# Weight scaling, loads and warm-up rearranged ahead of the loop, and some GpSimd work given to VectorE behind it, in a fused cross-attention and feed-forward kernel

## The edit

Ahead of the loop: the scaling of the feed-forward weights (`scale_gu`, `scale_d`) goes from DVE to POOL with the same operations; the transfers of `down_w`, `down_s` and `bout` are issued on ACT's queue in place of SP's; the 32 warm-up matmuls read a float16 identity in place of a float32 one; `set_t` stands before `set_a`; the leading lists of all engines are ordered anew. The loop's orders are the same. Behind the loop: DVE takes six of POOL's `p_lo` parts (`r_lo`: 0b and 3b of pair 30; 3a, 1b, 3b and 1a of pair 31) and the three steps of the sum of heads of batch b of pair 31 (`r_sum`), and all trailing lists are ordered anew. The diff cut to its core (the lists in part only):

```diff
 PE_BEFORE = script("""
-    set_a.0/n6 set_t.0/n2 set_b.0/n2 k:b.0/f3 k:a.0/f0 mx:1b.0/w12 mx:0a.0/w21 mx:0b.0/w03 ffn:3.0/n0 mt:b.0/n1
...
+    set_t.0/n6 set_a.0/n2 set_b.0/n0 k:b.0/f2 k:a.0/h1 mx:1b.0/w03 mx:0a.0/w21 mx:0b.0/w03 ffn:3.0/n1 g:b.0/f1
...
-    load_kvo.0 load_gate.0 xn.0 xn.1 x_hi.0 c_hi.0 x_hi.1 wout_t.0 c_hi.1 ones:0.0 ones:1.0 k_hi:b.0 k_hi:a.0 c_hi.2 xn.2
...
+    load_kvo.0 xn.0 c_hi.0 x_hi.0 xn.1 x_hi.1 wout_t.0 load_gate.0 c_hi.1 ones:1.0 xn.2 k_hi:b.0 k_hi:a.0
+    load_down.0 c_hi.2 ones:0.0 ffn_hi:3.0 x_hi.2 max_row:b.0 g_hi:b.0 ffn_hi:0.0 max_row:a.0 c_hi.3 k_hi:b.1
...
-    ones:3.0 ones:2.0 stats.0 mean.0 stats.1 eps.0 mean.1 eps.1 nmr.0 nmr.1 split_a.0 scale_gu.0 stats.2 mean.2
-    eps.2 split_b.0 nmr.2 k_lo:b.0 max:3b.0 max:2b.0 k_lo:a.0 max:1a.0 max:0b.0 max:1b.0 max:0a.0 ffn_lo:3.0
...
-    scale_d.0 max:1a.1 max:0a.1 max:0b.1 stats.4 max:1b.1 mean.4 g_lo:b.1 max:3a.1 ffn_lo:4.0 max:2a.1 eps.4
...
+    ones:2.0 ones:3.0 stats.0 stats.1 mean.0 eps.0 mean.1 nmr.0 eps.1 nmr.1 stats.2 mean.2 eps.2 stats.3 nmr.2
+    mean.3 eps.3 split_a.0 split_b.0 k_lo:b.0 k_lo:a.0 max:3b.0 max:2b.0 max:1a.0 max:0b.0 max:1b.0 max:0a.0
...
-    rstd.0 rstd.1 c_lo.0 x_lo.0 x_lo.1 c_lo.1 rstd.2 c_lo.2 rstd.3 p_lo:2a.0 p_lo:3a.0 p_lo:1b.0 x_lo.2 p_lo:0b.0
...
+    rstd.0 rstd.1 c_lo.0 x_lo.0 rstd.2 x_lo.1 c_lo.1 scale_gu.0 rstd.3 scale_d.0 p_lo:2a.0 p_lo:3a.0 p_lo:0b.0
...
-    load_q.0 load_x.0 load_x.1 load_c.0 load_c.1 load_up.0 load_pair.0 load_x.2 load_x.3 move.0 load_c.2 move.1
-    move_lo:b.0 move_hi:a.0 load_x.4 load_c.3 load_down.0 move_hi:b.0 move_lo:a.0 move_hi:a.1 move_lo:b.1
...
+    load_c.0 load_x.0 load_x.1 load_pair.0 load_q.0 load_up.0 load_x.2 load_x.3 load_c.1 move.0 load_x.4 load_c.2
+    move.1 move_hi:b.0 move_hi:a.0 load_pair.1 load_c.3 move_lo:b.0 move_lo:a.0 move_hi:a.1 move_lo:b.1
...
+    rsum:1b.29 norm:1b.29 max:1b.31 g_lo:b.31 finish.27 xt_lo.28 max:0b.31 x2.29 r_lo:0b.30 max:3a.31 max:2a.31
+    gate:1.28 stats2.29 up:1.28 mean2.29 h_lo:1.28 rsum:1a.30 eps2.29 norm:1a.30 r_lo:3b.30 gate:0.28 rsum:0b.30
+    nmr2.29 up:0.28 norm:0b.30 rsum:0a.30 norm:0a.30 r_lo:3a.31 rsum:1b.30 norm:1b.30 h_lo:0.28 r_lo:1b.31
+    g_lo:a.31 finish.28 xt_lo.29 r_lo:3b.31 x2.30 stats2.30 gate:1.29 mean2.30 rsum:1a.31 eps2.30 up:1.29
+    norm:1a.31 nmr2.30 r_lo:1a.31 h_lo:1.29 gate:0.29 rsum:0b.31 up:0.29 norm:0b.31 rsum:0a.31 h_lo:0.29
+    norm:0a.31 rsum:1b.31 norm:1b.31 r_sum:0b.31 r_sum:1b.31 r_sum:2b.31 xt_lo.30 finish.29 x2.31 stats2.31
+    mean2.31 eps2.31 gate:1.30 nmr2.31 up:1.30 xt_lo.31 gate:0.30 h_lo:1.30 up:0.30 h_lo:0.30 gate:0.31 gate:1.31
+    up:1.31 up:0.31 finish.30 h_lo:1.31 h_lo:0.31 finish.31
 """)
...
-    p_lo:3b.28 p_lo:3a.29 rstd2.27 sum:0a.28 p_lo:2a.29 sum:1a.28 sum:2a.28 c_lo.31 sum:0b.28 sum:1b.28 p_lo:0b.29
-    sum:2b.28 x_lo.31 p_lo:1a.29 p_lo:1b.29 rstd2.28 p_lo:2b.29 p_lo:0a.29 p_lo:3b.29 p_lo:2a.30 sum:0a.29
-    sum:1a.29 sum:2a.29 p_lo:3a.30 p_lo:1b.30 sum:0b.29 sum:1b.29 sum:2b.29 p_lo:0b.30 p_lo:1a.30 p_lo:3b.30
-    p_lo:0a.30 rstd2.29 p_lo:2b.30 p_lo:3a.31 p_lo:2a.31 sum:0a.30 sum:0b.30 sum:1a.30 sum:1b.30 sum:2a.30
-    p_lo:3b.31 sum:2b.30 p_lo:1b.31 p_lo:1a.31 p_lo:0b.31 p_lo:0a.31 p_lo:2b.31 rstd2.30 sum:0a.31 sum:1a.31
-    sum:0b.31 sum:1b.31 sum:2a.31 sum:2b.31 rstd2.31
+    p_lo:3b.28 p_lo:2a.29 c_lo.31 sum:0a.28 rstd2.27 sum:1a.28 p_lo:3a.29 sum:0b.28 sum:2a.28 sum:1b.28 sum:2b.28
+    p_lo:0b.29 p_lo:1b.29 x_lo.31 p_lo:3b.29 p_lo:0a.29 rstd2.28 p_lo:1a.29 p_lo:2b.29 p_lo:3a.30 sum:0a.29
+    sum:1a.29 sum:2a.29 p_lo:1a.30 sum:0b.29 sum:1b.29 sum:2b.29 p_lo:2a.30 p_lo:1b.30 p_lo:2b.30 p_lo:0a.30
+    rstd2.29 sum:0a.30 sum:1a.30 sum:2a.30 sum:0b.30 sum:1b.30 sum:2b.30 p_lo:2a.31 p_lo:0a.31 rstd2.30 p_lo:0b.31
+    p_lo:2b.31 sum:0a.31 sum:1a.31 sum:2a.31 rstd2.31
...
+        TAKEN = {"p_lo": "r_lo", "sum": "r_sum"}
+
+        def taker(kind, e, k):
+
+            taken = isinstance(e.g, int) and (TAKEN[kind], k, whose(e), 2 * e.g + period(e)) in DONE
+            return TAKEN[kind] if taken else kind
...
-                pe.wait_ge(done["p_lo"], count("p_lo", e, final("p_lo", e, (2 * hg, 2 * hg + 1))))
+                pool_parts = [u for u in (2 * hg, 2 * hg + 1) if taker("p_lo", e, u) == "p_lo"]
+                if pool_parts:
+                    pe.wait_ge(done["p_lo"], count("p_lo", e, final("p_lo", e, pool_parts)))
+                for u in (2 * hg, 2 * hg + 1):
+                    if u not in pool_parts:
+                        pe.wait_ge(done["r_lo"], count("r_lo", e, u))
...
-            pe.wait_ge(const_done, 1)
+            pe.wait_ge(const_done, 2)
             for _ in range(WARM):
-                mm(bank(0)[:, 0:WARM_N], ident[:], ident[:, 0:WARM_N], start=True, stop=True)
+                mm(bank(0)[:, 0:WARM_N], ident16[:], ident16[:, 0:WARM_N], start=True, stop=True)
             pe.wait_ge(memset_done, 2)
...
+            def load_down(e, k):
+                down = down_w.rearrange("(k p) i -> p k i", p=P)
+                act.dma_start(down_raw[:, :, 0:INTER], down).then_inc(ld_d, 16)
+                act.dma_start(down_raw[:, :, INTER:INTER + TAIL], down[:, :, FT * P:INTER]).then_inc(ld_d, 16)
+                act.dma_start(ds_col[:], down_s.rearrange("(k p) -> p k", p=P),
...
+            def p_rest_taken(e, u):
+                dve.wait_ge(done["p_hi"], count("p_hi", e, u))
+                row = lambda v: v.rearrange("p h n -> p (h n)")
+                V.tensor_tensor(row(p_lo[:, e.off % 2, u]), row(p_f[:, e.off % 2, u]), row(p_hi[:, e.off % 2, u]),
+                                ALU.subtract).then_inc(done["r_lo"], 1)
+
+            def head_sum_taken(e, part):
+                own = heads[:, e.off % 2]
+                if part == 0:
+                    dve.wait_ge(done["norm"], count("norm", e, final("norm", e, range(2))))
+                    o, a, b = own[:, :, 0:4], own[:, :, 0:4], own[:, :, 4:8]
+                elif part == 1:
+                    dve.wait_ge(done["r_sum"], count("r_sum", e, 0))
+                    o, a, b = own[:, :, 0:2], own[:, :, 0:2], own[:, :, 2:4]
+                else:
+                    dve.wait_ge(done["r_sum"], count("r_sum", e, 1))
+                    wait(dve, done["yt"], count("yt", pair_of(e).back(2)))
+                    o, a, b = yT[:, e.off // 2 % 2, :, e.off % 2, :], own[:, :, 0], own[:, :, 1]
+                V.tensor_tensor(o, a, b, ALU.add).then_inc(done["r_sum"], 1)
+
...
-            G.tensor_copy(ident16[:], ident[:])
+            G.tensor_copy(ident16[:], ident[:]).then_inc(const_done, 1)
...
+            def scale_gu(e, k):
+                pool.wait_ge(ld_f, 8 * 16)
+                for col in (gs_col[:, 0:FT], us_col[:, 0:FT], ts_col[:]):
+                    last = G.tensor_scalar(col, col, SC, None, ALU.mult)
+                last.then_inc(cols_scaled, 1)
+                pool.wait_ge(cols_scaled, 1)
+                for k in range(FT):
+                    G.tensor_scalar(gate_raw[:, k, :], gate_raw[:, k, :], gs_col[:, k:k + 1], None, ALU.mult)
+                    G.tensor_scalar(up_raw[:, k, :], up_raw[:, k, :], us_col[:, k:k + 1], None, ALU.mult)
+                G.tensor_scalar(tail_raw, tail_raw, ts_col[:], None, ALU.mult).then_inc(set_done["scale_gu"], 1)
+
+            def scale_d(e, k):
+                pool.wait_ge(ld_d, 5 * 16)
+                G.tensor_scalar(ds_col[:], ds_col[:], SC, None, ALU.mult).then_inc(ds_scaled, 1)
+                pool.wait_ge(ds_scaled, 1)
+                for k in range(2):
+                    last = G.tensor_scalar(down_raw[:, k, :], down_raw[:, k, :], ds_col[:, k:k + 1], None, ALU.mult)
+                last.then_inc(set_done["scale_d"], 1)
...
```

More of the change, by code:

```diff
@@ new lines @@
+    ffn:4.0/n0 mx:1a.1/w32 ffn:1.0/w1 av:1a.0/w0 mt:a.1/n7 av:0b.0/w2 k:b.2/f0 s:3a.1/w3 s:2a.1/w1 mx:1b.2/w32
+    k:a.2/h0 av:0a.0/w1 g:a.1/h2 s:1a.1/w3 s:3b.1/w1 s:1b.1/w0 mx:0a.2/w32 s:0b.1/w1 av:1b.0/w0 mx:0b.2/w23
+    g:b.2/h1 s:0a.1/w0 s:2b.1/w2 ffn:5.0/n1 mt:b.2/n0 mx:1a.2/w23 ffn:2.0/w1 av:1a.1/w3 yt.0/n1 av:0b.1/w2
+    mt:a.2/n6 k:b.3/f0 s:3a.2/w3 s:2a.2/w1 mx:1b.3/w32 k:a.3/h0 av:0a.1/w1 g:a.2/f2 s:1a.2/w3 s:3b.2/w1 s:1b.2/w0
+    mx:0a.3/w23 s:0b.2/w1 av:1b.1/w0 g:b.3/f1 mx:0b.3/w23 xt.0/n0 s:0a.2/w2 s:2b.2/w1 gu:1.0/n0 mx:1a.3/w32
@@ new lines @@
+    s:0a.6/w2 s:2b.6/w1 gu:1.4/n0 mx:1a.7/w32 gu:0.4/w1 av:1a.6/w2 mt:b.7/n6 k:b.8/f0 yt.5/n6 mt:a.7/n7 av:0b.6/w2
+    s:3a.7/w3 s:2a.7/w1 mx:1b.8/w23 k:a.8/h0 av:0a.6/w1 g:a.7/h2 s:1a.7/w3 s:3b.7/w1 s:1b.7/w0 mx:0a.8/w23
+    s:0b.7/w1 av:1b.6/w0 g:b.8/h1 mx:0b.8/w23 down.4/n0 xt.5/n1 s:0a.7/w3 s:2b.7/w1 gu:1.5/n1 mx:1a.8/w32
+    gu:0.5/w1 yt.6/n0 mt:b.8/n5 mt:a.8/n4 av:1a.7/w3 av:0b.7/w2 k:b.9/f0 s:3a.8/w3 s:2a.8/w1 mx:1b.9/w32 k:a.9/h0
+    av:0a.7/w1 g:a.8/h2 s:1a.8/w3 s:3b.8/w1 s:1b.8/w0 mx:0a.9/w32 s:0b.8/w1 av:1b.7/w0 g:b.9/f1 mx:0b.9/w23
@@ new lines @@
+    p_hi:1b.0 g_hi:b.1 exp:2b.0 xn.3 ffn_hi:4.0 max_row:b.1 p_hi:0a.0 p_hi:1a.0 p_hi:3b.0 ffn_hi:1.0 max_row:a.1
```

(113 more changed lines are left out.)

172 lines of the change are left out of this document (46 added, 126 removed).

## The program it belongs to

```python
# x, ctx: 64 batches of 64 x 256; 8 heads of 64; feed-forward width 704
def reference(x, ctx, Wq, Wkv, Wout, bout, gate_w, up_w, down_w, gate_s, up_s, down_s):
    a = layernorm(x)                                   # over the last axis
    q = einsum('oc,bcn->bon', Wq, a)                   # Wq 512 x 64
    k, v = split(einsum('oc,bcm->bom', Wkv, ctx), 2)   # then 8 heads each
    p = softmax(einsum('bhdi,bhdj->bhij', q, k))
    o = einsum('bhij,bhdj->bhid', p, v)
    x = x + einsum('oc,bcn->bon', Wout, merge_heads(o)) + bout
    f = layernorm(x)
    g, u = (f @ gate_w.T) * gate_s, (f @ up_w.T) * up_s
    return x + ((silu(g) * u) @ down_w.T) * down_s
```

## Baseline

| what | value |
|---|---|
| median of 3 runs | 881.74 us (880.77 to 886.56) |
| the profiled execution's own time | 879.56 us |
| its span | 877.8 us |
| busy PE, PE weight load, DVE | 96%, 76%, 85% of the span |
| busy ACT, POOL | 86%, 87% |
| chain that ended last: PE, DVE, POOL, issue | 56%, 18%, 12%, 7% |
| granted PE clock | full nearly throughout |

### Profiler output for the unedited kernel

How to read it: one execution, slowest core, us unless ns; L and a number is a source line. 1 busy time by engine, 2 the same in 40 slices (tenths; PEclk the granted TensorE clock), 3 DMA queues, 4 the chain that set the end, 5 groups by cost and what they waited for, 6 DMA issues and landing times.

```text
span 877.8 us, 32610 instructions
## 1 busy us (share of the span) xinstructions
PE 843.7 (96%) x12522; PEld 664.1 (76%) x12522; DVE 749.0 (85%) x1279; ACT 758.2 (86%) x1036; POOL 766.2 (87%) x586
## 2 busy tenths in 40 slices
PE   8779999999999999999999999999999999999996
PEld 8456677877777777787777778777777877777885
DVE  3989898988889889888988988898898889889754
ACT  2589998998998988899898889989888998999872
POOL 3069998999899999999999999999999999999991
PEclk9999999999999999999999999999999999999998
DMA  7534424334343332443333244333324433422400
GB/s 168 138 92 97 124 72 127 86 93 102 94 104 98 88 95 76 114 114 103 94 94 87 76 114 114 103 94 94 87 76 114 114 103 95 107 68 64 103 8 19
DMA packets 68143, 83.63 MB, mean 95 GB/s; under 512 B 13104, under 2 KB 39088, under 8 KB 68080
## 3 DMA queue, kind: packets, MB, share of 16 engines
q1 hardware_dynamic: 64416, 81.37, 36.5%
q10 hardware_dynamic: 3664, 1.38, 0.7%
HBM read 15.60 MB, written 4.19 MB: 23 GB/s over the span
## 4 chain that ended last, share of the span: by engine, by line
PE 56%; DVE 18%; POOL 12%; issue 7%; ACT 4%; SPq 2%; DMA 1%; DVEq 0%; ACTq 0%; POOLq 0%
PE duo L704 10%; PE duo L705 9%; POOL p_lo L1192 8%; PE duo L832 6%; DVE nmax L1035 6%; PE duo L716 5%; PE duo L821 4%; PE duo L734 3%; PE duo L780 3%; PE duo L736 3%; PE duo L735 3%; POOL heads L1207 2%; PE duo L774 2%; PE duo L757 2%; ACT p_f L890 2%
## 5 line engine op out<-in xcount | busy, mean ns | idle before, releaser
L1192 POOL TENSOR_TENSOR p_lo<-p_f,p_hi 128x1024 f16<-128x1024 f32 x256 | 542.8, 2137 | 4.6 <-ACT p_hi L852 4.1
L1035 DVE TENSOR_REDUCE nmax<-duo 128x4 f16<-128x1024 f32 x256 | 307.7, 1219 | 52.1 <-PE duo L716 51.2
L890 ACT ACTIVATE p_f<-duo 128x1024 f32<-128x1024 f32 x256 | 251.9, 1029 | 23.4 <-PE duo L705 12.9
L852 ACT ACTIVATE p_hi<-p_f 128x1024 f16<-128x1024 f32 x256 | 265.3, 1059 | 0.6
L704 PE MATMUL duo<-xc,km 128*128 128x256 f16 x1024 | 238.0, 274 | 4.7 <-DMA km<-kk_lo 1.0
L705 PE MATMUL duo<-xc,km 72*128 72x256 f16 x1024 | 237.5, 274 | 0.0
L734 PE MATMUL duo<-g_hi,p_hi 128*128 128x65 f16 x2048 | 197.7, 194 | 1.7 <-POOL p_lo L1192 1.0
L735 PE MATMUL duo<-g_lo,p_hi 128*128 128x64 f16 x2048 | 197.6, 192 | 0.0
L736 PE MATMUL duo<-g_hi,p_lo 128*128 128x65 f16 x2048 | 197.5, 193 | 0.0
L734 PEld LDWEIGHTS duo<-g_hi,p_hi 128*128 128x128 f16 x2048 | 186.5, 97 | 4.3 <-issue 1.4
L735 PEld LDWEIGHTS duo<-g_lo,p_hi 128*128 128x128 f16 x2048 | 186.1, 98 | 0.8
(11 more groups left out here) (96 smaller groups left out, 1375.6 us busy)
## 6 DMA issues: line engine op xcount, KB each, us to landing
km<-kk_hi SPq DMA_DIRECT2D x128, 256.0 KB, 3.8
km<-kk_lo SPq DMA_DIRECT2D x128, 128.0 KB, 2.4
xc<-stage SPq DMA_DIRECT2D x64, 128.0 KB, 2.3
x_in<-in_x_dram SPq DMA_DIRECT2D x32, 128.0 KB, 2.1
c_in<-in_ctx_dram SPq DMA_DIRECT2D x32, 128.0 KB, 2.2
x_pair<-in_x_dram SPq DMA_DIRECT2D x32, 128.0 KB, 2.2
xc<-stage SPq DMA_DIRECT2D x64, 64.0 KB, 2.1
out_dram<-late SPq DMA_DIRECT2D x32, 128.0 KB, 1.7
```

What stands on the lines that cost most here:

```text
L852: return nc.scalar.activation(o, i, ACT.Copy)
L890: nc.scalar.activation(p_f[:, e.off % 2, u].rearrange("p h n -> p (h n)"), in_bank("s", e, u), ACT.Exp).then_inc(done["exp"], 1)
L1035: V.tensor_reduce(nmax[:, e.off % 2, it, 4 * odd:4 * odd + 4], in_bank("mx", e, it, odd).rearrange("p (h n) -> p h n", n=N), AX_X, ALU.max ...
L1192: G.tensor_tensor(row(p_lo[:, e.off % 2, u]), row(p_f[:, e.off % 2, u]), row(p_hi[:, e.off % 2, u]), ALU.subtract).then_inc(done["p_lo"], 1)
```

## On the chip

Run time went down by 0.64%.

The kernel after takes 875.36 us, the median of 17 runs (872.83 to 879.68); the kernel before takes 880.75 us, the median of 17 beside it. The ratio is 0.9936 (95% interval 0.9919 to 0.9953): 0.64% less, or 5.6 us. The forecast was 869 us, 12.7 us less.

The account below looks back on a forecast made before the run. The prediction held the kernel bound by PE, with POOL close behind, so only the two ends could change: 881.7 - 9 (start) - 4 (end) = 868.7, rounded to 869 us, range 861 to 877.

Parts of the forecast that it names:

- The start, forecast at 9 us: Ahead of the loop: shorter warm-up, reordered transfers and DVE freed of the scaling, partly overlapping, counted together as 9 us.
- the first weight product could start at about 9 us: At the start: with a short float16 warm-up the first product waits only for the projection weights; about 9 in place of 15.4 us.
- 6 were forecast: At the start: 6 us won by starting the first product at about 9 us in place of 15.4.
- That this lead comes through to the end: From the start through the untouched loop: the start's 9 us were subtracted in full from the kernel's time.
- the first weights and scores: At the start: first product 6 us earlier; first scores' transfer, with five loads off its queue and others reordered, about 3 us.
- The named risk, POOL's scaling: At the start: POOL scales thirteen pieces, 10 us or more; if its first rests come no earlier, time stays at 878 us.
- The end, forecast at 4 us: Behind the loop: POOL is relieved of rests and sums, but PE has its own work there, so 4 us were counted.
- 14.7 us of relief for POOL: Behind the loop: six parts and three steps fewer for POOL, 12.2 + 2.5 us.
- The chance of 0.72: Whole kernel: chance given to faster by over 1%; within 1% had 0.23, slower by over 1% had 0.05.

Follow-up runs that it names:

- The start alone: The kernel after with the trailing lists of the kernel before, so POOL has all rests and sums behind the loop; 877.1 us, ratio 0.9949 to the kernel before.
- the end alone: The kernel before with the kernel after's trailing lists and DVE's six rests and three steps of one sum; 880.92 us, ratio 0.9988.

## Afterwards

### Why the prediction was right in its direction and too large

The measured gain is 0.64%, 5.6 us: 875.36 us against 880.75. **The main cause of its size is that the rearranged start wins about 9 us, of which two places in the new order of transfers on SP's queue lose about 4 us again by the ratios (6 to 7 us in the profiled execution), while the rearranged end wins about 1 us or nothing.** With those two places alone mended, the kernel took 871.31 us against 881.48 of the kernel before on the same chip (ratio 0.9888, or 9.9 us).

**The start, forecast at 9 us: right where it is made.** The forecast said that the first weight product could start at about 9 us once the warm-up is short; it started at 8.57 us, the warm-up taking 1.04 us in place of 13.86. The first high rows of the keys were made at 19.97 us in place of 26.80, a lead of 6.8 us where 6 were forecast. Pair 1's last exponential ended at 73.3 us in place of 82.6, a lead of 9.3 us. With the two places mended and the end as before, the kernel took 870.70 us against 879.77, 9.1 us less, or 9.3 by the ratio of 0.9894. The sizing was sound, though the 9.3 us of the traces are those of one pair of executions: another one with the old start reached the same landmark 5.1 us later.

**That this lead comes through to the end: the step that failed.** The forecast took the lead from the first weights and scores straight into the sum and didn't read the rest of the new list of transfers. It put the price of that order at nothing, without a reason. In the trace the lead was 8.4 us at pair 3, 5.5 at pair 4, and 2.0 at pair 8. SP works through its list in order. The low rows of batch a's keys of pair 4 were made by 113.2 us and issued at 129.84, behind the stages of pair 5, for which SP waited on POOL for 9.0 us; those of pair 8 were made by 218.9 us and issued at 235.48, behind a store for which SP waited on DVE for 13.3 us. PE waited 2.1 us for the rows at the first place, and 0.7 us for the rows and 1.4 us for stages behind the same store at the second, and then its granted clock was 1.2 GHz for 3.4 us each time. With the high and low rows of pair 4 put ahead of those stages and a load, and those of pair 8 ahead of the store, and nothing else changed, the lead was 7.9 us at pair 4 and 8.1 us at pair 12, no wait of PE for a transfer was left in either stretch, and the clock was full. From pair 1 to pair 12 the kernel after took 287.9 us, an execution of the same leading part in which the clock didn't fall 284.5, and the kernel with those rows put ahead 280.2: of 7.7 us about 3.4 are the clock and 4.3 the waits themselves, PE being idle for 2.1 and 2.2 us in the two stretches. That is an estimate: a third execution, with one fall in place of two, took 287.6. The medians lose less than the profiled one, in part probably since the clock didn't fall in every execution: by the ratios (0.9936 and 0.9888, whose intervals just touch) the two places cost about 0.5%, 4 us.

**The named risk, POOL's scaling: it didn't come about.** POOL scaled eleven pieces of 256 columns at 0.92 to 0.94 us each, above the 0.67 us taken for them, and two of 768 at 2.2 us. It was through at 34.4 us and then idle for 5.75 us until ACT's first float16 probabilities; its first rest began at 40.16 us in place of 48.76.

**The end, forecast at 4 us: the mis-sized term.** The forecast counted 14.7 us of relief for POOL and priced nothing on DVE's side. The start alone gave a ratio of 0.9949, the end alone 0.9988 (0.9968 to 1.0008), which is about 1 us for the end and can't be told from none; with the two places in SP's order mended, the new end gave 0.9888 and the old one 0.9894. Six traces put the result of pair 30 at 123.4 to 123.6 us after pair 27's exponentials, whichever end was used. What was in the way: a rest on DVE took 1.22 us where it began just as POOL's instruction ended, and 2.08 to 2.95 us in the other five cases, ending 1.08 to 1.09 us after the instruction that POOL was at; the six came to 13.7 us in place of 7.3. Where POOL's next instruction was a rest, it took 3.12 to 3.21 us in place of 2.14. DVE, busy for 5.83 us of the ten from 850 us before, was busy for 9.28, and took over from POOL as the engine that the end waits for: POOL had 12% of the chain of waits before and 1% after, DVE 18% and 22%. Over the last 80 us POOL's rests were 42% of it with the old end and none with the new one, where DVE's rests were 13%. With the six rests cut to 64 of 1024 columns pair 30 came 2.5 us earlier and PE's matmuls led the chain; by the ratios the kernel's time fell by 0.6 and 1.0 us, on one chip it was 2.2 us under the old end. So the forecast of 4 us would have been too large even with these rests free. That they cost DVE time is shown; how much of it is the turns taken with POOL, and how much DVE's own work, stays open.

The Trainium skill, "SBUF — State Buffer", section "SBUF: two separate sides", says that DVE and GpSimd have one pair of ports in common, held for a whole instruction, and that a DVE instruction with two SBUF inputs needs it against a GpSimd instruction that reads SBUF. The traces agree: a DVE rest of 64 columns, 0.2 us of work at the shortest, took up to 1.7 us. By that rule a DVE operation with one input in PSUM stays out of it, and the trace bears this out: of DVE's `g_lo`, the same shapes with one input in PSUM, 44 lay wholly inside one instruction of POOL and took 1.21 to 1.22 us.

The range (861 to 877 us) held the time by its width: the middle of it was missed by 6 us, and for two reasons that it did not name. The chance of 0.72 for more than 1% faster was too high: it rested on a sum whose larger term was measured up to the first scores only.

### What to carry to other kernels

A lead won at the start is worth what survives to the steady part. Follow it along a landmark that every iteration has, and where it drops, look first at a queue that is worked through in order, for something finished that stands behind something that waits. The chain of waits names only the last wait before it; the queue's own waits name the long one. When work moves from GpSimd to VectorE, add up what it costs there beside a busy GpSimd, above all for operations with two inputs in SBUF. Here they took turns with GpSimd's: a rest of 2.13 us on GpSimd became 1.22 us on VectorE, and while one engine worked the other's rest waited, so by these durations a move saved about 0.9 us (an estimate), and the receiving engine's own work waited meanwhile.
